# Attention scores as eight narrow products instead of two wide ones, and a score exponential without its bias operand

## The chip, the cores and the metric

The kernel runs on one core of a Trainium2 chip. The metric is the device time of one execution in microseconds (us). TensorE is called PE below (PEld its weight loads), VectorE DVE, ScalarE ACT, GpSimd POOL, and the sync engine, which issues most transfers, SP.

## The reference

The input is four images of 128 channels by 4096 tokens. Two layers are computed for each image (cut to what matters here; `conv1x1` adds a bias and applies a leaky ReLU):

```python
# layer 0: attention over 4096 x 4096 token pairs, 64 channels deep
e1, e2 = conv1x1(gn(x), w1), conv1x1(gn(x), w2)       # 64 x 4096 each
asm    = conv1x1(gn(x), wa)                           # 128 x 4096
score  = softmax(einsum('nci,ncj->nij', e1, e2), axis=2)
x      = x + einsum('nij,ncj->nci', score, asm)

# layer 1: additive attention, lower triangle only
t      = tokens(x)
s      = einsum('bija,a->bij', tanh(f[:, :, None] + g[:, None] + b1), w2) + b2[0]
e      = exp(s) * tril(ones, -1)
t      = t + einsum('bij,bjh->bih', e / (e.sum(-1, keepdims=True) + 1e-10), ln(t))
# then an expert layer: gate, top 8 tokens per expert, two small products, scatter back
```

Multiplying every `e` of a row by the same factor leaves `e / sum` unchanged if the 1e-10 is multiplied by it too.

## The kernel before

Everything is float32. A planner (`Order`, `plan`) lists the work as stages with estimated spans, lays them out greedily in time for PE, ACT, DVE, POOL and SP, and so fixes each engine's instruction order before the kernel is built. A change to a stage's estimated span can change that order. At run time the engines are tied by semaphores only. Names of stages that matter:

- Layer 0, for each image b. `Ea` and `Ev` make e1 (tile e1_twice, held twice, on partitions 0 to 63 and 64 to 127), e2 (tile e2_and_minus_max, two halves of tokens on the two partition halves) and asm. `M` (lines 1058 to 1074) multiplies a block of 128 query tokens with 1024 key tokens into two PSUM banks, 128 times per image, and DVE takes the row maxima (line 1357). Two M's are in flight: M(m) waits for the maxima of M(m-2).
- `QK` (lines 972 to 984) makes the same scores transposed, 256 keys by 512 queries in two banks (4 and 5); DVE subtracts the maximum (line 1381), ACT exponentiates 128x1024 in place (`EX`, line 913), `PV` multiplies with asm (helper `columns`, lines 940 to 945), POOL sums the probabilities. There are 128 QK per image. QK waits until DVE has used the previous one. The score banks are single-buffered.
- Layer 1. ACT computes tanh of 128x2048 or less (`T`, line 896), PE reduces four of them into 512-column score tiles (`TR`, line 959), ACT takes `E` = exp(score + b2) (line 908), `C` multiplies with the tokens (again `columns`), DVE and POOL accumulate. `FAa` (line 1245) adds 1e-10 to the denominator.
- In every image after the first, layer 0 of the image runs beside layer 1 of the image before it.

The array is used in different shapes. `columns` and TR issue four products of 128 rows by 32 columns to four column groups, which run side by side. QK and M issue two products of 64 rows by 128 columns to the two row halves, which also run side by side. Each float32 product appears in the trace as two MATMUL records, each behind its own LDWEIGHTS record.

Of the kernel before, what the change touches and what calls it, by code (L numbers as in the profile page):

```python
# [8 lines left out]
BLK = 128  # L9
# [60 lines left out]
class Order:  # L70
# [18 lines left out]
    def put(self, eng, kind, a, span, behind, rank, late=0.0, ring=None):  # L89
        me = (eng, kind) + a  # L90
        assert me not in self.stages, me
        self.stages[me] = (span, [x for x in behind if x is not None], rank, late)
        if ring:
            self.ring[me] = ring
        return me
# [107 lines left out]
def max_banks(b, m):  # L203

    return (4 + 2 * (m % 2)) if b else 2 * (m % 2)
# [7 lines left out]
def plan():  # L213
# [36 lines left out]
    for i, (n, t) in enumerate(es):  # L250
        x = blocks[n]
        w = (CHUNK - x.off(t)) / CHUNK
        behind = [("PE", "TR", 4 * n + 3, t), prior_e]
        if i >= NEB:
            behind += [("PE", "C") + es[i - NEB], ("POOL", "D") + es[i - NEB]]
        prior_e = put("ACT", "E", (n, t), 0.19 + 0.43 * w, behind, 1)
        done = [prior_e]
        if t == x.diag:
            done.append(put("DVE", "K", (n, t), 0.3, [prior_e], 0))
        put("PE", "C", (n, t), 0.02 + 0.86 * w, done, 3)  # L260
        behind = [("PE", "C", n, t)]
        if x.before[t] is not None:
            behind.append(("DVE", "C", x.before[t], t))
            if x.first:
                y = blocks[x.before[t]]
                behind.append(("DVE", "FAd", y.b, y.s, t))
        put("DVE", "C", (n, t), 0.05 + 0.6 * w, behind, 1)
        behind = list(done)
        if x.before[t] is not None:
            behind.append(("POOL", "D", x.before[t], t))  # L270
            if x.first:
                y = blocks[x.before[t]]
                behind.append(("PE", "FAa", y.b, y.s, t))
        put("POOL", "D", (n, t), 0.05 + 1.25 * w, behind, 2)
# [208 lines left out]
def hybrid_kernel(nc, x, pack, sel, wg, b1all, b2all, out, y1_dram, y2_dram, p_dram, eo_dram):  # L483
# [8 lines left out]
    with ctx:  # L492
        def sb(name, shape):
            return ctx.enter_context(nc.sbuf_tensor(name, shape, f32))

        def sem(name):
            return ctx.enter_context(nc.semaphore(name))
# [30 lines left out]
        TOP = sb("top_values", [EXP, 8])  # L528
        GM = sb("gate_chunk_max", [EXP, NCH])
        PL = sb("pooled", [128, EXP, BATCH])  # L530

        XTB = XP[:, 0:SUP].rearrange("p (i c) -> p i c", c=128)
        PROB = XP[:, SUP:TOK].rearrange("p (a u q) -> p a u q", a=2, u=2)
# [44 lines left out]
        def pk(k, rows=128):  # L578
            a, z = _AT[k]
            return PK[0:rows, a:z]  # L580
# [37 lines left out]
        s_acc = sem("context_added")  # L618
        s_ds = sem("exp_summed")
        s_y2 = sem("context_residual_added")  # L620
        s_gm = sem("gate_chunk_max_ready")
        s_lx = sem("gate_max_ready")
        s_le = sem("gate_exp_ready")
# [258 lines left out]
        @block.scalar  # L882
        def _(act):
            act.wait_ge(s_const, 16)
            act.wait_ge(s_ones, 2)

            def T(R, k):
                blk, g = blocks[R // 4], R % 4
                if k == 0 and R >= 2:
                    act.wait_ge(s_tr, at["tr", (R - 2, PER - 1)])  # L890
                if blk.first and g == 0 and k == 0:

                    act.wait_ge(s_wf, at["wf", ("L5", blk.b, PER * blk.s + PER - 1)])
                q = blk.start(k, g)
                kg = 16 * blk.jb + 4 * k + g
                nc.scalar.activation(S[:, 4 * (R % 2) + k, q:SUP], F[:, SUP * blk.s + q:SUP * blk.s + SUP], ACT.Tanh,  # L896
                                     bias=keypart(blk.b, kg, kg + 1)).then_inc(s_th, 1)

            def E(n, t):
                blk, e = blocks[n], o.es[n, t]  # L900
                off = blk.off(t)
                act.wait_ge(s_tr, at["tr", (4 * n + 3, t)])
                if e >= NEB:

                    old = es[e - NEB]
                    act.wait_ge(s_cx, at["c", old])
                    act.wait_ge(s_ds, at["ds", old])
                nc.scalar.activation(EB[:, e % NEB, off:CHUNK], PS[:, t, off:CHUNK], ACT.Exp, bias=pk("b2")).then_inc(s_ex, 1)  # L908

            def EX(P):  # L910
                act.wait_ge(s_sm, P + 1)
                z = PROBS[P % NPB]
                nc.scalar.activation(z, z, ACT.Exp).then_inc(s_pe, 1)  # L913

            def g6(b):
                act.wait_ge(s_lx, b + 1)
                nc.scalar.activation(LOG, LOG, ACT.Exp, bias=SM[0:EXP, 9:10], accum_out=SM[0:EXP, 10:11]).then_inc(s_le, 1)

            play("ACT", {"T": T, "E": E, "EX": EX, "g6": g6})
            for g in range(GRP):  # L920
                act.wait_ge(s_h, g + 1)
                if g >= 2:

                    act.wait_ge(s_ht, g - 1)
                nc.scalar.activation(HS[g % 2], PS[:, g % 2, :], ACT.Gelu).then_inc(s_g, 1)

            act.wait_ge(s_oc, GRP)
            eo_v = eo_dram.rearrange("b (g q) o -> q b g o", q=4)
            for q in range(4):
                act.dma_start(eo_v[q], ES[32 * q:32 * q + BATCH, :, :]).then_inc(s_eo, 16)  # L930
            act.wait_ge(s_eo, 64)
            for u in range(2):
                act.dma_start(EO[EXP * u:EXP * u + EXP, :, :], eo_dram.rearrange("b e o -> e b o")).then_inc(s_eol, 16)

        @block.tensor
        def _(pe):
# [3 lines left out]
            def columns(y, w, z, start=True, stop=True):  # L940
# [3 lines left out]
                    last = mm(y[h, :], w[:, h], z, start=start, stop=stop, skip_group_check=True)  # L944
                return last

            def TR(R, t):
                blk, g = blocks[R // 4], R % 4
                if R == 0 and t == 0:

                    pe.wait_ge(s_mxd, NPAIR)
                    pe.wait_ge(s_wf, at["wf", ("L5", 0, PER - 1)])
                pe.wait_ge(s_th, 4 * R + 4)
                if g == 0 and blk.before[t] is not None:

                    pe.wait_ge(s_acc, at["acc", (blk.before[t], t)])
                off = blk.off(t)
                for k in range(UNITS):
                    last = mm(PS[32 * k:32 * k + 32, t, off:CHUNK], w2k[:, g, :],  # L959
                              S[:, 4 * (R % 2) + k, CHUNK * t + off:CHUNK * t + CHUNK], start=(g == 0), stop=(g == 3))  # L960
                last.then_inc(s_tr, 1)
# [10 lines left out]
            def QK(P):  # L972
                cc, p = P // PPC, P % PPC
                b, c = cc // NCH, cc % NCH
                if P % (NCH * PPC) == 0:

                    pe.wait_ge(s_mxd, NPAIR * b + NPAIR if b else 1)
                if P:
                    pe.wait_ge(s_sm, P)
                for u in range(2):  # L980
                    h = slice(HALF * u, HALF * u + HALF)
                    last = mm(PS[:, 4 + u, :], E2P[h, BLK * p:BLK * p + BLK], E1[h, CHUNK * c:CHUNK * c + CHUNK],  # L982
                              start=True, stop=True)
                last.then_inc(s_qk, 1)

            def PV(P):
                cc, p = P // PPC, P % PPC
# [70 lines left out]
            def M(b, m):  # L1058
                ib, h = m // (NCH // 2), m % (NCH // 2)
                if m == 0:  # L1060
                    for key in (("Ev", b, NCH - 1),) + tuple(x[1:] for x in max_free(b)):
                        pe.wait_ge(s_wf, at["wf", key])
                    if b:

                        pe.wait_ge(s_pe, NCH * b * PPC)
                        pe.wait_ge(s_pvc, NCH * b)
                if m >= 2:
                    pe.wait_ge(s_mxd, NPAIR * b + m - 1)
                i = max_banks(b, m)
                for u in range(2):  # L1070
                    z = slice(HALF * u, HALF * u + HALF)
                    last = mm(PS[:, i + u, :], E1[z, BLK * ib:BLK * ib + BLK], E2P[z, CHUNK * h:CHUNK * h + CHUNK],  # L1072
                              start=True, stop=True)
                last.then_inc(s_mxq, 1)

            def M1_(b, i):
                y = fill_waits(pe, ("M1", b, i))
# [108 lines left out]
        def _(dve):  # L1186
# [54 lines left out]
            def FAa(b, s, t):  # L1241
                y = filled(dve, ("FAa", b, s, t))
                if b + s + t:
                    dve.wait_ge(s_y2, NCH * b + PER * s + t)
                v.tensor_scalar(RD[:, :], y, DEN_EPS, None, ALU.add).then_inc(s_wf, 1)

            def FAb(b, s, t):
                dve.wait_ge(s_wf, at["wf", ("FAa", b, s, t)])
# [180 lines left out]
            def g12(b, t):  # L1429
                dve.wait_ge(s_plm, b + 1)  # L1430
                v.tensor_copy(PL[:, :, b:b + 1], PS[:, 4, 0:EXP][:, :, None]).then_inc(s_pl, 1)

            dve.wait_ge(s_const, 16)
            play("DVE", {"K": K, "C": C, "M0": M0, "F1": F1, "F2a": F2a, "F2b": F2b, "F3": F3, "FAa": FAa, "FAb": FAb, "FAc": FAc,
                  "FAd": FAd, "L1": L1, "L2": L2, "L3": L3, "L4": L4, "L5": L5, "G1": G1, "G2": G2, "G3": G3, "G4": G4,
                  "Ea": Ea, "Ev": Ev, "M": M, "M1": M1_, "SM": SM_, "g1": g1, "g2": g2, "g3": g3, "g4": g4, "g5": g5, "g5c": g5c,
# [82 lines left out]
```

## Time and profile before

| | us |
|---|---|
| median of 3 runs (5626.51 to 5635.45) | 5635.01 |
| the profiled execution | 5644.24 |
| its span, first to last instruction | 5642.1 |
| PE busy | 5018.4 (89%) |
| ACT busy | 4944.3 (88%) |
| DVE busy | 2650.0 (47%) |
| POOL busy | 2019.8 (36%) |

The granted TensorE clock of the execution was 0.950 of full speed on average, and 1.00 in most stretches between 100 and 4700 us. PE's busy time overstates its work, since a matmul's end is modelled and its tail lies over the next one. A view that is grouped by line (for instance line 982) shows all instructions that this line issued.

### The profile page before, as it was taken

How to read it: one execution, taken by the hardware profiler on the slowest of the kernel's cores; microseconds unless marked ns; L12 is line 12 of the kernel's file. 1: busy time of each engine (PE TensorE's matmuls, PEld its weight loads, DVE VectorE, ACT ScalarE, POOL GpSimd, SP SyncE). 2: the span in 40 equal slices, each digit the busy share in tenths (PEclk: the TensorE clock that was granted, in tenths of full speed). 3: DMA queues.
4: the chain of work that ended last, by engine and by line, in shares of the span. 5: the costliest groups of instructions: out<-in, count | busy, mean ns of one | idle time of the engine just before them, and what ended most of it. 6: DMA issues, size and time to landing. Idle time of an engine off the chain costs nothing.

```text
span 5642.1 us, 91535 instructions
## 1 busy us (share of the span) xinstructions
PE 5018.4 (89%) x38551; PEld 1556.1 (28%) x38551; DVE 2650.0 (47%) x3558; ACT 4944.3 (88%) x4186; POOL 2019.8 (36%) x1643
## 2 busy tenths in 40 slices
PE   6999989999999979999999988999999976666657
PEld 2323322222233332222333332222333321111113
DVE  8864556544454566544454566544444560000142
ACT  0139999999999989999999989999999999999960
POOL 1475521135555411135565411135555511111110
PEclk8999999999999979999999979999999998888977
DMA  0000000000000010000000010000000010000028
GB/s 30 12 20 5 16 28 1 1 9 12 10 16 11 29 33 1 1 8 12 10 16 10 22 40 1 1 9 10 12 11 16 18 48 1 1 1 1 6 108 292
DMA packets 39496, 125.27 MB, mean 22 GB/s; under 512 B 4464, under 2 KB 5424, under 8 KB 31984
## 3 DMA queue, kind: packets, MB, share of 16 engines
q1 hardware_dynamic: 38272, 119.03, 6.3%
q8 instruction: 305, 5.00, 0.4%
q14 instruction: 103, 0.84, 0.0%
q10 hardware_dynamic: 816, 0.39, 0.0%
HBM read 89.85 MB, written 29.56 MB: 21 GB/s over the span
## 4 chain that ended last, share of the span: by engine, by line
PE 66%; ACT 19%; DVE 8%; issue 5%; POOL 1%; DMA 0%; ACTq 0%; DVEq 0%; POOLq 0%; SPq 0%
PE ps L959 24%; PE ps L944 21%; ACT tanh_slots L896 17%; PE ps L982 9%; PE ps L1072 7%; DVE row_max_parts L1357 3%; PE ps L1033 1%; PE ps L1119 1%; ACT exp_scores L908 1%; PE ps L1010 1%; PE ps L1027 1%; DVE e_and_minus_max L1344 0%; ACT _tokens_second_and_probs L913 0%; PE ps L1135 0%; DVE _tokens_second_and_probs L1381 0%
## 5 line engine op out<-in xcount | busy, mean ns | idle before, releaser
L896 ACT ACTIVATE tanh_slots<-query_part,key_part 128x2048 f32<-128x2048 f32 (+41 forms) x3072 | 4144.5, 1426 | 75.3 <-PE ps L959 74.0
L959 PE MATMUL ps<-tanh_slots,packed 128*32 128x512 f32 (+2 forms) x18432 | 2101.0, 593 | 368.1 <-ACT tanh_slots L896 340.8
L851 POOL TENSOR_TENSOR context_and_exp_sums<-context_and_exp_sums,exp_scores 128x512 f32<-128x512 f32 (+3 forms) x544 | 640.2, 1197 | 1934.0 <-ACT exp_scores L908 1452.7
L959 PEld LDWEIGHTS ps<-tanh_slots,packed 128*32 128x32 f32 x18432 | 569.8, 115 | 1771.6 <-issue 977.5
L1357 DVE TENSOR_REDUCE row_max_parts<-ps 128x1 f32<-128x1024 f32 x512 | 608.2, 1220 | 335.7 <-PE ps L1072 320.7
L1381 DVE TENSOR_TENSOR _tokens_second_and_probs<-ps,e_and_minus_max 128x1024 f32<-128x1024 f32 x342 | 417.3, 1220 | 707.8 <-PE ps L982 386.6
L1217 DVE TENSOR_TENSOR context_and_exp_sums<-context_and_exp_sums,ps 128x512 f32<-128x512 f32 (+3 forms) x544 | 342.1, 637 | 754.5 <-PE ps L944 752.4
L944 PE MATMUL ps<-_tokens_second_and_probs,asm_tokens 128*32 128x512 f32 x5472 | 650.1, 596 | 1.3 <-ACT _tokens_second_and_probs L913 1.3
L865 POOL TENSOR_TENSOR conv_prob_sums<-conv_prob_sums,_tokens_second_and_probs 128x512 f32<-128x512 f32 x320 | 413.8, 1293 | 624.6 <-ACT _tokens_second_and_probs L913 621.9
L1072 PE MATMUL ps<-e_and_minus_max,e_twice 64*128 64x512 f32 x2048 | 536.9, 625 | 65.2 <-DVE row_max_parts L1357 58.1
L982 PE MATMUL ps<-e_twice,e_and_minus_max 64*128 64x512 f32 x2048 | 575.5, 639 | 12.4 <-DVE _tokens_second_and_probs L1381 5.5
L913 ACT ACTIVATE _tokens_second_and_probs<-_tokens_second_and_probs 128x1024 f32<-128x1024 f32 x342 | 359.4, 1051 | 176.1 <-DVE _tokens_second_and_probs L1381 173.4
L867 POOL TENSOR_TENSOR conv_prob_sums<-conv_prob_sums,_tokens_second_and_probs 128x512 f32<-128x512 f32 x320 | 414.5, 1295 | 25.1
L908 ACT ACTIVATE exp_scores<-ps,packed 128x512 f32<-128x512 f32 (+3 forms) x576 | 359.8, 644 | 61.8 <-PE ps L959 58.6
L944 PE MATMUL ps<-exp_scores,normed_tokens_first 128*32 128x512 f32 (+3 forms) x3328 | 377.8, 580 | 16.2 <-DVE exp_scores L1201 12.9
L1381 DVE TENSOR_TENSOR probs_third<-ps,e_and_minus_max 128x1024 f32<-128x1024 f32 x170 | 207.4, 1220 | 348.7 <-PE ps L982 183.2
L944 PE MATMUL ps<-probs_third,asm_tokens 128*32 128x512 f32 x2720 | 325.4, 596 | 0.0
L865 POOL TENSOR_TENSOR conv_prob_sums<-conv_prob_sums,probs_third 128x512 f32<-128x512 f32 x160 | 207.0, 1294 | 328.7 <-ACT probs_third L913 327.1
L1072 PEld LDWEIGHTS ps<-e_and_minus_max,e_twice 64*128 64x128 f32 x2048 | 168.1, 186 | 426.3 <-DVE row_max_parts L1357 244.8
L982 PEld LDWEIGHTS ps<-e_twice,e_and_minus_max 64*128 64x128 f32 x2048 | 156.1, 184 | 419.9 <-issue 237.1
L944 PEld LDWEIGHTS ps<-_tokens_second_and_probs,asm_tokens 128*32 128x32 f32 x5472 | 156.5, 109 | 415.1 <-issue 378.9
L913 ACT ACTIVATE probs_third<-probs_third 128x1024 f32<-128x1024 f32 x170 | 178.6, 1051 | 94.0 <-DVE probs_third L1381 92.8
(163 smaller groups left out, 2693.8 us busy)
## 6 DMA issues: line engine op xcount, KB each, us to landing
y_scratch<-residual_chunks SPq DMA_DIRECT2D x64, 256.0 KB, 2.0
tanh_slots<-in_wg SPq DMA_DIRECT2D x16, 1024.0 KB, 11.1
residual_chunks<-y_scratch SPq DMA_DIRECT2D x63, 256.0 KB, 2.8
residual_chunks<-in_x SPq DMA_DIRECT2D x32, 256.0 KB, 2.7
e_and_minus_max<-p_scratch SPq DMA_DIRECT2D x32, 256.0 KB, 3.3
query_part<-in_x SPq DMA_DIRECT2D x4, 1024.0 KB, 5.0
normed_tokens_first<-in_x SPq DMA_DIRECT2D x4, 1024.0 KB, 7.1
p_scratch<-e_twice SPq DMA_DIRECT2D x4, 1024.0 KB, 6.7
```

Of the source, the lines that this page charges most:

```text
L851: pool.tensor_tensor(dst, dst, src, ALU.add).then_inc(s_ds, 1)
L865: pool.tensor_tensor(dst, dst, src[:, 0, :], ALU.add).then_inc(s_pt1, 1)
L867: pool.tensor_tensor(dst, dst, src[:, 1, :], ALU.add).then_inc(s_ps, 1)
L896: nc.scalar.activation(S[:, 4 * (R % 2) + k, q:SUP], F[:, SUP * blk.s + q:SUP * blk.s + SUP], ACT.Tanh, bias=keypart(blk.b, kg, kg + 1)).t ...
L908: nc.scalar.activation(EB[:, e % NEB, off:CHUNK], PS[:, t, off:CHUNK], ACT.Exp, bias=pk("b2")).then_inc(s_ex, 1)
L913: nc.scalar.activation(z, z, ACT.Exp).then_inc(s_pe, 1)
L944: last = mm(y[h, :], w[:, h], z, start=start, stop=stop, skip_group_check=True)
L959: last = mm(PS[32 * k:32 * k + 32, t, off:CHUNK], w2k[:, g, :], S[:, 4 * (R % 2) + k, CHUNK * t + off:CHUNK * t + CHUNK], start=(g == 0), ...
L982: last = mm(PS[:, 4 + u, :], E2P[h, BLK * p:BLK * p + BLK], E1[h, CHUNK * c:CHUNK * c + CHUNK], start=True, stop=True)
L1072: last = mm(PS[:, i + u, :], E1[z, BLK * ib:BLK * ib + BLK], E2P[z, CHUNK * h:CHUNK * h + CHUNK], start=True, stop=True)
L1357: v.tensor_reduce(MX[:, ib, h:h + 1], PS[:, i:i + 2, :].rearrange("p a b -> p (a b)"), AXX, ALU.max)\
L1381: v.tensor_tensor(PROBS[P % NPB], PS[:, 4:6, :], NMB[:, cc % NBC, None, :].to_broadcast([128, 2, CHUNK]), ALU.add).then_inc(s_sm, 1)
```

## The change

QK and M each issue eight products of 64 rows by 32 columns (four column groups in each row half) with the same operands and the same two PSUM banks. The score exponential loses its bias operand, so that every e lacks the factor exp(b2); the 1e-10 of the denominator is multiplied with exp(-b2), which ACT and DVE compute once at the start, before DVE's first other instruction. The planner's span for E goes from 0.19 to 0.10 us plus the part that grows with width.

```diff
-        prior_e = put("ACT", "E", (n, t), 0.19 + 0.43 * w, behind, 1)
+        prior_e = put("ACT", "E", (n, t), 0.10 + 0.43 * w, behind, 1)
...
+        EPS = sb("context_epsilon", [128, 2])
+        s_eps = sem("context_epsilon_ready")
...
             act.wait_ge(s_const, 16)
             act.wait_ge(s_ones, 2)
+            nc.scalar.activation(EPS[:, 0:1], pk("b2"), ACT.Exp, scale=-1.0).then_inc(s_eps, 1)
...
-                nc.scalar.activation(EB[:, e % NEB, off:CHUNK], PS[:, t, off:CHUNK], ACT.Exp, bias=pk("b2")).then_inc(s_ex, 1)
+                nc.scalar.activation(EB[:, e % NEB, off:CHUNK], PS[:, t, off:CHUNK], ACT.Exp).then_inc(s_ex, 1)
...
+            def narrow(bank, w, z):
+
+                for j in range(4):
+                    h = slice(32 * j, 32 * j + 32)
+                    for u in range(2):
+                        k = slice(HALF * u, HALF * u + HALF)
+                        last = mm(PS[h, bank + u, :], w[k, h], z[k, :], start=True, stop=True, skip_group_check=True)
+                return last
...
-                for u in range(2):
-                    h = slice(HALF * u, HALF * u + HALF)
-                    last = mm(PS[:, 4 + u, :], E2P[h, BLK * p:BLK * p + BLK], E1[h, CHUNK * c:CHUNK * c + CHUNK],
-                              start=True, stop=True)
-                last.then_inc(s_qk, 1)
+                narrow(4, E2P[:, BLK * p:BLK * p + BLK], E1[:, CHUNK * c:CHUNK * c + CHUNK]).then_inc(s_qk, 1)
...
-                i = max_banks(b, m)
-                for u in range(2):
-                    z = slice(HALF * u, HALF * u + HALF)
-                    last = mm(PS[:, i + u, :], E1[z, BLK * ib:BLK * ib + BLK], E2P[z, CHUNK * h:CHUNK * h + CHUNK],
-                              start=True, stop=True)
-                last.then_inc(s_mxq, 1)
+                narrow(max_banks(b, m), E1[:, BLK * ib:BLK * ib + BLK], E2P[:, CHUNK * h:CHUNK * h + CHUNK]).then_inc(s_mxq, 1)
...
-                v.tensor_scalar(RD[:, :], y, DEN_EPS, None, ALU.add).then_inc(s_wf, 1)
+                v.tensor_scalar(RD[:, :], y, EPS[:, 1:2], None, ALU.add).then_inc(s_wf, 1)
...
             dve.wait_ge(s_const, 16)
+            dve.wait_ge(s_eps, 1)
+            link(v.tensor_scalar(EPS[:, 1:2], EPS[:, 0:1], DEN_EPS, None, ALU.mult))
```

## Rows read from the trace of the kernel before

**Rows 1.** The page, the chain that ended last: share of each engine.
```profile
PE 66%; ACT 19%; DVE 8%; issue 5%; POOL 1%; DMA 0%; ACTq 0%; DVEq 0%; POOLq 0%; SPq 0%
```
**Rows 2.** Stretches: window, length, busy PE, PEld, DVE, ACT, POOL, clock, DMA share, GB/s.
```profile
132.00:434.00 302.00, 299.12 (x1879) 93.97 (x1875) 225.77 (x245) 74.19 (x71) 176.52 (x140) 1.00 0.05 15
...
800.00:1200.00 400.00, 367.25 (x2521) 110.76 (x2521) 238.56 (x262) 394.70 (x242) 60.63 (x49) 0.99 0.01 1
1200.00:1900.00 700.00, 696.62 (x5774) 210.28 (x5778) 312.12 (x394) 683.21 (x604) 403.39 (x324) 1.00 0.04 13
...
4700.00:5460.00 760.00, 500.38 (x3822) 126.37 (x3822) 97.25 (x174) 727.95 (x565) 118.14 (x98) 0.87 0.01 4
```
**Rows 3.** Stretches, QK alone (line 982): window, length, PE busy, PEld busy.
```profile
132.00:434.00 302.00, 75.51 (x276) 22.66 (x276) 1.00 0.05 15
434.00:4450.00 4016.00, 491.12 (x1740) 130.94 (x1740) 0.98 0.04 13
```
**Rows 4.** Timeline of PE: start, length, engine, line, operation, shape, count.
```profile
1703.22 1.92 PE L944 MATMUL ps<-probs_third,asm_tokens 128*32 128x512 f32 x16
1705.07 1.13 PE L982 MATMUL ps<-e_twice,e_and_minus_max 64*128 64x512 f32 x4
1706.13 0.64 PE L944 MATMUL ps<-exp_scores,_tokens_second_and_probs 128*32 128x256 f32 x8
```
**Rows 5.** Timeline of PE's weight loads in the first of those stages.
```profile
1703.67 0.13 PEld L944 LDWEIGHTS ps<-probs_third,asm_tokens 128*32 128x32 f32 x4 [0.30 <-issue]
1704.10 0.13 PEld L944 LDWEIGHTS ps<-probs_third,asm_tokens 128*32 128x32 f32 x4 [0.30 <-issue]
```
**Rows 6.** Weight loads by line, shortest/median/longest ns: QK, and PV in `columns`.
```profile
L982 PEld LDWEIGHTS ps<-e_twice,e_and_minus_max x2048: 182/186/187, 74.1 to 4465.7; 64*128 64x128 f32 x187
L944 PEld LDWEIGHTS ps<-_tokens_second_and_probs,asm_tokens x5472: 106/110/110, 125.3 to 4478.7; 128*32 128x32 f32 x196
```
**Rows 7.** Timeline of PE, from 64-row products to 128-row transposes of equal column width.
```profile
232.63 1.88 PE L1072 MATMUL ps<-e_and_minus_max,e_twice 64*128 64x512 f32 x8
...
234.44 0.66 PE L1010 MATMUL ps<-packed,residual_chunks 128*128 128x128 f32 x4
```
**Rows 8.** Timeline of PE, the expert layer's second product: 32 short narrow matmuls.
```profile
5539.73 1.06 PE L1158 MATMUL ps<-tanh_slots,tmp_high 128*4 128x128 f32 x32
```
**Rows 9.** Groups by line and shape of ACT: count, busy us, mean ns.
```profile
L896 ACT ACTIVATE tanh_slots<-query_part,key_part 128x2048 f32<-128x2048 f32 x1032 | 1973.6, 1993 | 5.2 <-PE ps L959 4.9
L913 ACT ACTIVATE _tokens_second_and_probs<-_tokens_second_and_probs 128x1024 f32<-128x1024 f32 x342 | 359.4, 1051 | 176.1 <-DVE _tokens_second_and_probs L1381 173.4
L908 ACT ACTIVATE exp_scores<-ps,packed 128x512 f32<-128x512 f32 x480 | 317.4, 680 | 48.7 <-PE ps L959 46.1
...
L896 ACT ACTIVATE tanh_slots<-query_part,key_part 128x1536 f32<-128x1536 f32 x8 | 12.5, 1563 | 0.0
```
**Rows 10.** Stretches, the score exponential alone (line 908): window, length, ACT busy (count).
```profile
800.00:1200.00 400.00, 32.38 (x48) 0.99 0.01 1
1200.00:1900.00 700.00, 45.27 (x75) 1.00 0.04 13
...
434.00:5460.00 5026.00, 359.80 (x576) 0.96 0.04 12
```
**Rows 11.** Timeline of ACT at the end of one block of layer 1, late in the kernel.
```profile
4813.12 0.67 ACT L908 ACTIVATE exp_scores<-ps,packed 128x512 f32<-128x512 f32 x1
4814.77 0.69 ACT L908 ACTIVATE exp_scores<-ps,packed 128x512 f32<-128x512 f32 x1 [0.98 <-PE ps L959]
4815.93 0.69 ACT L908 ACTIVATE exp_scores<-ps,packed 128x512 f32<-128x512 f32 x1 [0.47 <-PE ps L959]
4816.51 1.99 ACT L896 ACTIVATE tanh_slots<-query_part,key_part 128x2048 f32<-128x2048 f32 x1
```
**Rows 12.** Timeline of POOL, DVE and ACT at the start of the kernel.
```profile
1.03 13.75 POOL L831 MEMSET tanh_slots<- 128x16384 f32 x1
...
10.82 2.47 DVE L1310 BATCH_NORM_STATS2 channel_stats<-query_part 128x6 f32<-128x512 f32 x4 [10.82 <-DMA normed_tokens_first<-in_x]
...
122.87 1.28 ACT L913 ACT_TABLE_LOAD   x1 [122.87 <-DVE _tokens_second_and_probs L1381]
```

## The prediction

> **What bounds the kernel now.** I read the chain that ended last first: two thirds of it are PE, a fifth ACT [rows 1]. Then the busy time by stretch. From 132 to 434 us PE is busy for 299 of 302 us and ACT for 74: PE alone bounds. In the conv stretches (434-700, 1200-1900, 2450-3200 and 3750-4450, 2416 us in all) QK and PV of one image run beside tanh of another; of 700 us PE is busy 697 and ACT 683, so both are full and ACT has 2.4% to spare. In the three stretches with row maxima beside tanh (800-1200, 2150-2450, 3420-3750, 1030 us) ACT is busy 395 of 400 us. In the last 760 us ACT has 728, PE 500 [rows 2]. So a gain on PE alone is worth its full size only before 434 us; in the conv stretches it is worth at most what ACT has to spare plus what ACT itself gains. A gain on ACT counts in the rest.
>
> **What a wide product costs.** The timeline of PE shows PV (16 matmuls), QK (4) and C, with starts at 1703.22, 1705.07 and 1706.13 [rows 4]. Groups of four column matmuls start 0.43 apart [rows 5] (0.427 from 4 x 0.427 = 1.71), so PV streams 1.71 us and QK, two passes over 512 columns, 0.854. QK takes 1706.13 - 1705.07 = 1.06: 0.21 us more than it streams. A load of 64x128 weights takes 186 ns, one of 128x32 takes 110 [rows 6]: the rest of each is latency that the next one does not pay. In PV the same overhead shows as 1.85 - 1.71 = 0.14, in which the same wait at a change of shape and one narrow load lie. The 0.07 between 0.21 and 0.14 is close to the 76 ns between the loads. I take 0.08 us as the difference of an exposed load.
>
> **Part 1, narrow products.** Removed: one exposed wide load, for a narrow one, -0.076 to -0.08 us for each QK or M that comes after a change of shape. Streaming stays 0.854 us if all eight run side by side, as the four of PV and the two of QK do. Added: six more product starts before the last of the group runs. Four loads of 110 ns together take 0.13 us [rows 5], so a next one starts after some 7 ns; the last of eight starts 6 x 6.6 = 0.039 us later than the last of two, and the change of shape that follows waits for it. Net -0.041 us. The bounds: -0.08 if the late last product costs nothing, -0.02 if a next one starts after 10 ns rather than 7, and above zero if eight don't overlap fully (rivals). I take -0.041, since both its terms are read from neighbouring rows. The change of shape itself stays: between M (64x128) and transposes (128x128), where only the rows change, the transposes start 234.44 - 232.63 = 1.81 us after eight matmuls that stream 4 x 0.427 = 1.71 [rows 7], so 0.10 us goes there too. 128x32 and 64x32 differ in rows just as these do.
> How many are exposed: QK in the conv stretches and shortly beyond them are 1740 / 4 = 435, and their mean PE busy is 491.12 / 435 = 1.13 us [rows 3], which is that of the QK just read [rows 4], so all are exposed. Before 434 us there are 276 / 4 = 69 QK [rows 3]; M's mostly follow one another or a QK, so I count 69 entries there. 435 x 0.041 = 17.8 us and 69 x 0.041 = 2.8 us. ACT has to follow in the conv stretches: 17.8 of 2416 us is 0.7%, and it has 2.4% to spare [rows 2] even without part 2. In the row-maximum stretches ACT bounds, and PE's gain is cover for part 2. From 70 to 132 us M is paced by DVE's maxima: nothing there.
>
> **Part 2, exponential without bias.** Tanh with a bias operand takes 1993 ns for 2048 elements and 1563 for 1536, so 0.84 ns each and 273 fixed; EX, without bias, 1051 - 1024 x 0.84 = 191 fixed; E, with bias and reading PSUM, 680 - 512 x 0.84 = 250 [rows 9]. The bias operand is worth 273 - 191 = 82 ns by tanh against EX, 250 - 191 = 59 by E against EX. I take 85, the first one rounded up, since those two differ in the bias but not in the memory that they read; 59 is kept as the low bound. The Trainium skill (ScalarE: Activation LUTs, What ACT_TABLE_LOAD costs) states about 93 ns for each such operand; by that the 576 E's would be 54 us rather than 49. The trace agrees with it within 11 ns by the larger of its two readings.
> Not all of it arrives. At the end of a block four E's follow four TR's: the second and third wait 0.98 and 0.47 us for PE [rows 11]. What is saved on the first two is waited away, and what is saved on the third and on the fourth, which follows a tanh, is kept: half, 0.0425 us for each E. 48 E's in 400 us [rows 10] make 124 in the row-maximum stretches: -5.3 us. 75 in 700 us make 259 in the conv stretches, where PE bounds and they are cover only: 0. The remaining 576 - 124 - 259 = 193: -8.2 us. If all is kept and ACT bounds everywhere, 317 x 0.085 = 27 us; if 59 ns are halved, 9. FAa gets a pointer for its constant on 32 instructions of DVE, which is busy 47% of the span; nothing.
>
> **Part 3, the start.** DVE's first instruction ran at 10.82 us, released by a transfer; POOL's memset of the tanh slots ends at 1.03 + 13.75 = 14.78 [rows 12]. ACT waits for that memset already, but had nothing to do until 122.87. Now DVE waits for ACT: memset 14.78, table load 1.28, a tiny exponential of about 0.2 (the fixed part above), semaphores and a tiny DVE instruction of about 0.3: DVE's statistics start near 16.6, 5.8 us later. Behind that wait stands all of DVE's queue, and group statistics, e1, e2 and the row maxima hang on it. The table load at 122.87, which was waited for, falls away: -1.3. Net +4.5 us. Bounds: +3.2 (load done ahead of the wait) and +6.
>
> **Sum.** +4.5 - 2.8 - 17.8 - 5.3 - 8.2 = -29.6 us. The profiled execution takes 5644.2 (span 5642.1), the median of the runs is 9.2 us lower at 5635.0. Forecast for the median: 5605. With the bounds: at 0.08 per product and everything of E kept, +3.2 - 5.5 - 34.8 - 10.5 - 16.4 = -64, 5571; at 0.02 per product and 59 ns halved, +6 - 1.4 - 8.7 - 3.7 - 5.7 = -13.5, 5621.
>
> **Rivals.** (a) No wait at the change of shape between 128x32 and 64x32. Then each QK saves some 0.2 us more. PE would gain 85 us in the conv stretches, but ACT limits it to 2.4% of 2416, 58 us, and what E gives there: 5605 - 50 = 5555. Rows 7 speak against it. Chance 0.07.
> (b) The new order eats the gain. The planner sees shorter E's and lays all engines out anew; with single-buffered score banks and in-order queues one badly placed wait of 0.5 us in each of the some sixty blocks of layer 1 is 30 us. Nothing in the trace tells its sign. Time 5635, within 11 us. Chance 0.18.
> (c) Slower: eight narrow products don't run side by side, or PE cannot feed them. A product of 8 now is 16 matmuls and 16 loads instead of 4 and 4. It decides from the point where the stream grows by 0.041 us, 5% of 0.854. If the two row halves went one after the other, each product would cost 0.81 us more: 504 x 0.81 = 410 us on PE's path and part of the 374 late M's on top, about 6100 us. The trace has no product in eight parts. Against it: 32 matmuls with their loads, in four column groups, took 1.06 us including the last one's tail [rows 8], 33 ns each, so 16 would be fed in 0.53 us, below 0.854. The Trainium skill (TensorE: Matmul & The Clock Gate, "Wait - 56ns, not 53.3ns?") states that without hardware decoding the sequencer spends about 62 ns on each matmul; by that 16 would take 0.99 us, 0.14 over the stream, and the time would be about 5670. The 33 ns above speak against that here. Chance 0.13.
>
> **How the numbers follow.** Forecast with its own range 5571 to 5621: 0.62. (a) 0.07, (b) 0.18, (c) 0.13. 0.2% of the time, 11 us, is about what a measurement can tell from no change. Faster by more: 0.60 of the forecast, (a), and a little of (b): 0.69. Same: 0.02 and most of (b): 0.18. Slower: (c): 0.13. The range of 8 in 10 takes in the forecast and (b): 5568 to 5646; (a) and (c) are left out, 0.20.
>
> **What would show it.** After: a QK between column products takes 1.02 us from its start to that of the next stage, not 1.06, and 0.98 if the late last start is free; its loads 110 ns, not 186; the gap at the change of shape unchanged. E of 512 columns takes about 595 ns, the waits for PE before the second and third grow. DVE starts at about 16.6 us. I am wrong if QK's matmuls start more than 0.43 us apart between the passes, or if ACT's waits grow in the conv stretches by more than E shrinks.

## The result and the profile after

| | before | after |
|---|---|---|
| median, us (4 runs each) | 5633.78 | 5562.07 |
| profiled execution, us (span) | 5644.24 (5642.1) | 5560.79 (5558.8) |
| PE busy, us | 5018.4 | 4966.9 |
| ACT busy, us | 4944.3 | 4878.4 |
| mean granted clock | 0.950 | 0.953 |

The ratio is 0.9874, with a 95% interval of 0.9861 to 0.9886: 72 us faster, where 30 were forecast and 5568 was the low end of the range. Line numbers have moved: the narrow products are line 956, TR 971, `columns` 947, tanh 899, E 911.

The single instructions that I had priced came out as priced. The timeline of PE after, as in [rows 4] (start, length, engine, line, shape, count):

```profile
1700.78 1.93 PE L947 MATMUL ps<-probs_third,asm_tokens 128*32 128x512 f32 x16
1702.63 1.09 PE L956 MATMUL ps<-e_twice,e_and_minus_max 64*32 64x512 f32 x16
1703.65 1.92 PE L947 MATMUL ps<-_tokens_second_and_probs,asm_tokens 128*32 128x512 f32 x16
1705.51 1.09 PE L956 MATMUL ps<-e_twice,e_and_minus_max 64*32 64x512 f32 x16
1706.53 1.07 PE L947 MATMUL ps<-context_and_exp_sums,ones 128*32 128x512 f32 x8
```

A QK takes 1703.65 - 1702.63 = 1.02 us to the start of the next stage, where it took 1.06. PV before it takes 1.85 as before, so the wait at the change of shape is what it was. Each product of 512 columns streams for 0.43 us in each of its two passes, so 16 matmul records in 1.02 us mean that all eight products run side by side. The loads of QK by line (shortest, median, longest ns), against 186 in [rows 6]:

```profile
L956 PEld LDWEIGHTS ps<-e_twice,e_and_minus_max x8192: 102/105/173, 79.9 to 4431.8; 64*32 64x32 f32 x200
```

E by shape, against [rows 9], and ACT and DVE at the start, against [rows 12]:

```profile
L911 ACT ACTIVATE exp_scores<-ps 128x512 f32<-128x512 f32 x480 | 268.7, 590 | 31.1 <-PE ps L971 27.4 <-issue 0.7
```
```profile
14.86 1.28 ACT L888 ACT_TABLE_LOAD   x1 [14.86 <-POOL tanh_slots L833]
16.16 0.20 ACT L888 ACTIVATE context_epsilon<-packed 128x1 f32<-128x1 f32 x1
16.47 0.15 DVE L1438 TENSOR_SCALAR context_epsilon<-context_epsilon 128x1 f32<-128x1 f32 x1 [16.47 <-ACT context_epsilon L888]
16.66 2.47 DVE L1313 BATCH_NORM_STATS2 channel_stats<-query_part 128x6 f32<-128x512 f32 x4
```

E takes 590 ns, not 680 (595 forecast), and DVE's statistics start at 16.66 us (16.6 forecast). The other 42 us of 72 must lie in something that no single instruction shows. The new planner span had given PE, ACT, DVE and POOL another order, so I first took the change apart into its three parts: order, exponential, products.

### The profile page after: what moved, and what is told of

It reads as the page before. It is cut to its first block and busy times, and to the rows that moved or that the text cites. A ratio compares the mean times of both kernels' runs of the same rounds, so it can differ in the third digit from the quotient of the medians.

```text
span 5558.8 us, 116112 instructions
## 1 busy us (share of the span) xinstructions
PE 4966.9 (89%) x50839; PEld 1449.1 (26%) x50839; DVE 2669.8 (48%) x3559; ACT 4878.4 (88%) x4187; POOL 2022.1 (36%) x1643
## 5 line engine op out<-in xcount | busy, mean ns | idle before, releaser
L971 PE MATMUL ps<-tanh_slots,packed 128*32 128x512 f32 (+2 forms) x18432 | 2078.1, 588 | 339.2 <-ACT tanh_slots L899 299.9
L956 PE MATMUL ps<-e_and_minus_max,e_twice 64*32 64x512 f32 x8192 | 526.7, 600 | 67.8 <-DVE row_max_parts L1360 59.6
L956 PE MATMUL ps<-e_twice,e_and_minus_max 64*32 64x512 f32 x8192 | 557.5, 601 | 6.7 <-DVE _tokens_second_and_probs L1384 4.5
L911 ACT ACTIVATE exp_scores<-ps 128x512 f32<-128x512 f32 (+3 forms) x576 | 302.1, 553 | 37.0 <-PE ps L971 33.1
L867 POOL TENSOR_TENSOR conv_prob_sums<-conv_prob_sums,probs_third 128x512 f32<-128x512 f32 x160 | 206.6, 1291 | 332.4 <-ACT probs_third L916 331.1
L956 PEld LDWEIGHTS ps<-e_and_minus_max,e_twice 64*32 64x32 f32 x8192 | 112.8, 106 | 460.7 <-DVE row_max_parts L1360 258.9
L869 POOL TENSOR_TENSOR conv_prob_sums<-conv_prob_sums,probs_third 128x512 f32<-128x512 f32 x160 | 208.1, 1301 | 12.6
```

The lines of the kernel that those rows point to most:

```text
L867: pool.tensor_tensor(dst, dst, src[:, 0, :], ALU.add).then_inc(s_pt1, 1)
L869: pool.tensor_tensor(dst, dst, src[:, 1, :], ALU.add).then_inc(s_ps, 1)
L956: last = mm(PS[h, bank + u, :], w[k, h], z[k, :], start=True, stop=True, skip_group_check=True)
```

## Experiments: the three parts, one by one

Each kernel was compared with the kernel before on the same chip. e1 to e4:

```diff
# e1: the kernel before, order alone
-        prior_e = put("ACT", "E", (n, t), 0.19 + 0.43 * w, behind, 1)
+        prior_e = put("ACT", "E", (n, t), 0.10 + 0.43 * w, behind, 1)
# e2: the kernel before, exponential alone (and the epsilon at the start)
-  ... PS[:, t, off:CHUNK], ACT.Exp, bias=pk("b2")).then_inc(s_ex, 1)
+  ... PS[:, t, off:CHUNK], ACT.Exp).then_inc(s_ex, 1)
# e3: the kernel before, QK and M through narrow(...) alone
# e4: the changed kernel in the old order
-        prior_e = put("ACT", "E", (n, t), 0.10 + 0.43 * w, behind, 1)
+        prior_e = put("ACT", "E", (n, t), 0.19 + 0.43 * w, behind, 1)
```

e1: 

> The kernel before with the planner's span of E at 0.10 instead of 0.19 and nothing else, so that only the order of instructions changes. Theory A (the new order carries what my sum lacks, some 50 us): 5580 to 5595 us, ratio about 0.991. Theory B (the order is neutral, and the exponential without bias gives its whole 0.1 us in each of 576 places): within 10 us of before, ratio 0.998 to 1.002. Theory C (order and exponential fit each other; the order alone plans with a time that ACT does not keep): slower, 5640 to 5660.

e2: 

> The kernel before with the exponential without bias (and the epsilon at the start), in the old order and with wide products. Theory A: half of the saving is waited away, -29 + 4.5 us or so, 5610. Theory B: all of it arrives, -58 + 4.5: 5580. Theory C: part arrives, 5600 to 5615, since the old order has the engines wait where it was laid out for the longer E.

e3: 

> The kernel before with the eight narrow products, old order, bias kept. By my prediction -21 us, 5613. Theory B: the products give little where ACT is full, less than 10 us. If the products give 40 us or more, the missing gain lies here, and my 0.041 us per product undercounts what hangs on it (DVE's subtraction and EX start earlier too).

e4: 

> The changed kernel with the planner's span of E back at 0.19: narrow products and no bias in the old order. My prediction's sum, which knew no change of order: 5605. Theory A: 5600 to 5610, so that 40 to 50 us are the order's. Theory B: 5562, as the changed kernel. Theory C: between, 5575 to 5595.

e5 is the changed kernel with `bias=pk("b2")` and the plain 1e-10 back, e6 the changed kernel with the two loops over u of the kernel before in QK and M.

e5: 

> The changed kernel with the bias operand kept on the exponential: narrow products in the new order. If the order (0.9930 alone) and the products (0.9965 alone) are independent: 0.9895, about 5586 where before is 5645. If the products give nothing once the order has moved work out of the stretches in which PE is full: 0.993, 5605.

e6: 

> The changed kernel with the wide products back: exponential without bias in the new order. If order (0.9930) and exponential (0.9931) are independent: 0.986, about 5566, as fast as the changed kernel (0.9874), so that the narrow products add nothing there. If the products are worth their 20 us here too: 0.991, 5594. The granted clock in the last 950 us will say which part is the clock's.

| kernel | order | no bias | narrow | ratio to before (95%) |
|---|---|---|---|---|
| e1 | new | | | 0.9930 (0.9912 to 0.9948) |
| e2 | | yes | | 0.9931 (0.9908 to 0.9955) |
| e3 | | | yes | 0.9965 (0.9951 to 0.9979) |
| e4 | | yes | yes | 0.9959 (0.9946 to 0.9972) |
| e5 | new | | yes | 0.9940 (0.9917 to 0.9964) |
| e6 | new | yes | | 0.9914 (0.9898 to 0.9931) |
| changed | new | yes | yes | 0.9874 (0.9861 to 0.9886) |

e3, the products alone, is my term (-20 us measured, -2.8 - 17.8 forecast). e1, the order alone, gives 40 us for which the sum had nothing. In the old order both edits together (e4) gain 0.41%, 23 us: near the 30 of my sum, which knew no new order. So theory A holds for the order. But the parts don't add up: e2 alone gains 0.69%, and adding the products to it (e4) makes it no faster. Neither A, B nor C foresaw that. The table has all eight combinations, so each part can be read four times, by what it adds to what is there already. The gains, in per cent of the time before:

| part | added to the kernel before | added to one other part | added to both others |
|---|---|---|---|
| order | 0.70 (e1) | 0.17 (to e2), 0.25 (to e3) | 0.85 (to e4) |
| no bias | 0.69 (e2) | 0.16 (to e1), 0.06 (to e3) | 0.66 (to e5) |
| narrow | 0.35 (e3) | -0.10 (to e1), -0.28 (to e2) | 0.40 (to e6) |

Each difference of two kernels carries an uncertainty of some 0.2 to 0.3%. So e5 came out near the second value that was expected of it (0.993, not 0.9895), and e6 at the second of its own (0.991, not 0.986).

The stretches show part of the reason. I cut one profiled execution of each kernel at the same tanh's (number 0, 150, 400, 767, 900 and so on), and grouped the pieces: those in which the granted clock of the kernel before was 0.99 or more (the conv stretches, seven pieces), and the rest (three pieces with row maxima and image change, and the last stretch). Sums in us, each piece rounded to 1:

| | before | e1 | e2 | e3 | e4 | e5 | e6 | changed |
|---|---|---|---|---|---|---|---|---|
| full clock | 2911 | 2876 | 2902 | 2891 | 2892 | 2869 | 2867 | 2854 |
| rest | 2113 | 2099 | 2065 | 2125 | 2115 | 2095 | 2097 | 2088 |

Where the clock is full, order gives 35, exponential 9 and products 20, in sum 64, and all three together 57. Read in the four ways of the table above, the order takes 22 to 38 us off these pieces, the products 7 to 20, the exponential -1 to 15: here the least that the order gives is more than the most that another part gives. In the rest, the same edits give anything from -48 to +12, and the order there -14, +32, -30 and -27. These are two different things, and I took them in turn.

## What the new order does

Here is one image's worth of pieces (tanh 400 to 767, to 900, to 1160) of the kernel before and of e1, all engines: window, length, busy time of PE, PEld, DVE, ACT, POOL, clock, DMA share, GB/s.

```profile
1083.00:1710.00 627.00, 613.73 (x4945) 181.29 (x4946) 281.07 (x327) 610.95 (x530) 319.57 (x255) 1.00 0.03 11
1710.00:1954.00 244.00, 238.39 (x2030) 76.80 (x2030) 121.78 (x205) 242.33 (x201) 125.45 (x105) 1.00 0.05 16
1954.00:2347.00 393.00, 342.99 (x2372) 115.64 (x2370) 244.81 (x335) 362.35 (x307) 56.46 (x50) 0.91 0.05 16
```
```profile
1085.00:1698.00 613.00, 601.50 (x4847) 177.46 (x4849) 281.22 (x326) 602.84 (x525) 307.05 (x245) 1.00 0.04 11
1698.00:1945.00 247.00, 245.34 (x2087) 75.36 (x2079) 111.83 (x148) 245.77 (x204) 133.34 (x111) 1.00 0.03 11
1945.00:2334.00 389.00, 340.20 (x2422) 116.94 (x2422) 259.37 (x395) 362.75 (x308) 61.88 (x55) 0.94 0.07 20
```

The first piece, full of PE work, loses 98 matmuls and is 14 us shorter; PE's busy time in it falls by 12. The second gains 57 matmuls for 3 us, since PE had room there (238 of 244 busy, now 245 of 247), and DVE has 57 instructions fewer. The third gains 50 matmuls and 60 DVE instructions, and is no longer. Line 913 alone (EX, window, length, busy, count), then line 1278 alone (the normalisation of tokens, of the gate in the main), each for the kernel before and for e1:

```profile
1083.00:1710.00 627.00, 97.59 (x93) 1.00 0.03 11
1710.00:1954.00 244.00, 36.77 (x35) 1.00 0.05 16
```
```profile
1085.00:1698.00 613.00, 92.68 (x88) 1.00 0.04 11
1698.00:1945.00 247.00, 42.15 (x40) 1.00 0.03 11
```
```profile
1710.00:1954.00 244.00, 9.47 (x28) 1.00 0.05 16
1954.00:2347.00 393.00, 6.69 (x20) 0.91 0.05 16
```
```profile
1698.00:1945.00 247.00, 4.09 (x12) 1.00 0.03 11
1945.00:2334.00 389.00, 12.05 (x36) 0.94 0.07 20
```

Five of the first piece's 93 EX moved from the first piece into the second, and the gate's normalisation moved from the second into the third. Layer 1's tanh's run ahead: in the new order the last EX of the second image stands behind 888 tanh's, in the old one behind 865. Work of PE left the stretches that PE bounds for those in which it waits. If that is the mechanism, it can be pushed. e10, e11 and e13 are the changed kernel with another planner span, e14 the kernel before with 0.07:

```diff
-        prior_e = put("ACT", "E", (n, t), 0.10 + 0.43 * w, behind, 1)
+        prior_e = put("ACT", "E", (n, t), 0.07 + 0.43 * w, behind, 1)   # e10; 0.13 in e11, 0.04 in e13
```

e10: 

> The changed kernel with the planner's span of E at 0.07 instead of 0.10. Theory A (a shorter planned E lets the planner put tanh ahead and moves layer 0's last stages out of the stretches in which PE is full into the next, so more of it is faster still): in the plan the last QK of the second image stands behind 904 tanh's, not 888 (865 at 0.19); 5540 to 5560. Theory D (each order is a throw of the dice): anywhere between 5550 and 5630.

e11: 

> The same with 0.13: the last QK of the second image stands behind 883 tanh's. Theory A: close to the changed kernel, 5560 to 5580. Theory D: anywhere between 5550 and 5630.

e13: 

> The changed kernel with the planner's span of E at 0.04: the last QK of the second image stands behind 907 tanh's (904 at 0.07, 888 at 0.10). Theory A: about as 0.07, 5525 to 5545. Theory D: anywhere.

e14: 

> The kernel before (bias, wide products) with the planner's span of E at 0.07 and nothing else. Theory A: more than e1's 0.9930, by as much as 0.07 gained over 0.10 in the changed kernel (0.9806 to 0.9874, 0.007): 0.986, about 5565. Rival: the later layer 0 only pays with the faster E and the narrow products, 0.993 or above.

| span of E in the planner | tanh's ahead of the second image's last EX | ratio, exponential and products changed | ratio, neither changed |
|---|---|---|---|
| 0.19 | 865 | 0.9959 (e4) | 1 |
| 0.13 | 883 | 0.9859 (e11) | |
| 0.10 | 888 | 0.9874 (changed) | 0.9930 (e1) |
| 0.07 | 904 | 0.9806 (0.9788 to 0.9823) (e10) | 0.9890 (0.9871 to 0.9909) (e14) |
| 0.04 | 907 | 0.9828 (0.9813 to 0.9843) (e13) | |

The later layer 0 is laid against the tanh's, the faster, in both columns, with 0.10 and 0.13 as well as 0.04 and 0.07 too close together to tell apart. That leaves three levels, and a throw of the dice (theory D) would put three levels in this order one time in six; the second column uses the same orders and is no independent throw. The pieces at full clock say it more sharply: from 0.10 to 0.07 they shrink from 2854 to 2839 us (e10) and from 2876 to 2863 (e14). e14 gained less than expected, 0.9890 where 0.986 was.

Is the faster plan simply the more accurate one? The planner's spans run from one start to the next: it plans a tanh of 2048 elements with 1.90 us, and tanh's follow one another every 1.89 us, though each takes 1.99. So E is to be read in the same way, from its start to that of the tanh behind it, in the kernel before and in the changed one:

```profile
4818.40 0.68 ACT L908 ACTIVATE exp_scores<-ps,packed 128x512 f32<-128x512 f32 x1
4818.97 7.67 ACT L896 ACTIVATE tanh_slots<-query_part,key_part 128x2048 f32<-128x2048 f32 x4
```
```profile
4820.91 0.59 ACT L911 ACTIVATE exp_scores<-ps 128x512 f32<-128x512 f32 x1
4821.39 28.48 ACT L899 ACTIVATE tanh_slots<-query_part,key_part 128x2048 f32<-128x2048 f32 x15
```

E takes 0.57 us of ACT's time before and 0.48 after. For the changed kernel the plans of 0.50 (a span of 0.07) and 0.47 (0.04) are nearer to that than 0.53 (0.10). For the kernel before they are not: 0.53 is nearer to 0.57 than 0.50 is, and yet 0.07 (e14) is the faster. So accuracy alone does not explain the order of the times.

## What the granted clock does

In the last stretch (tanh 2430 to the end) e2 and e4 run the same code in the same order, and neither has a narrow product there. One row each of all engines, for e2, e4 and the changed kernel:

```profile
4482.00:5406.00 924.00, 635.06 (x4952) 175.20 (x4948) 198.68 (x401) 893.48 (x760) 150.07 (x132) 0.89 0.03 10
```
```profile
4488.00:5444.00 956.00, 661.63 (x4972) 187.38 (x4968) 200.35 (x406) 897.18 (x763) 152.28 (x132) 0.85 0.03 10
```
```profile
4445.00:5379.00 934.00, 647.24 (x5012) 187.24 (x5008) 214.90 (x446) 893.88 (x760) 153.66 (x134) 0.88 0.04 11
```

32 us between the first two, with ACT's work equal within 4 and the clock at 0.89 against 0.85, a mixture of the 2.4 and 1.2 GHz levels. A block's end in e4, ACT's timeline:

```profile
4800.11 0.60 ACT L911 ACTIVATE exp_scores<-ps 128x512 f32<-128x512 f32 x1 [0.16 <-PE ps L971]
4801.72 0.60 ACT L911 ACTIVATE exp_scores<-ps 128x512 f32<-128x512 f32 x1 [1.01 <-PE ps L971]
4802.58 0.60 ACT L911 ACTIVATE exp_scores<-ps 128x512 f32<-128x512 f32 x1 [0.26 <-PE ps L971]
4803.07 2.01 ACT L899 ACTIVATE tanh_slots<-query_part,key_part 128x2048 f32<-128x2048 f32 x1
```

E waits for TR, and here the 32 matmuls of the four TR's before these E's take 5.25 us, where they take 3.64 in e7, below. If the low clock is the cause, PE must be kept busy while it waits for tanh. e7 does that to e4, e8 to the changed kernel:

```diff
                 last.then_inc(s_tr, 1)
+                if t == PER - 1 and g < 3 and done[0] == PPC * NCH * BATCH:   # the last PV is issued
+                    if copied[0]:
+                        pe.wait_ge(s_pl, copied[0])
+                        copied[0] = 0
+                    for _ in range(max(1, 6 * len(blk.ts) // PER)):
+                        columns(PS[:, 4, 256:512], ONES[:, :], pk("w1b")[:, 0:256])
```

e7: 

> e4 (narrow, no bias, old order) plus idle work: once the last PV is issued, PE does up to 6 small column products into an unused bank after three of four tanh groups, in time in which it waits for tanh. Theory clock (what differs between e2's and e4's last stretches, 924 and 956 us with the same instructions, is the TensorE clock granted there, 0.89 and 0.85): the clock goes to 1.0 there, E's wait less for TR, the last stretch falls to 925 us or less, the whole to about 5590. Theory no clock: the added products only take PE time, same or slower, 5625 to 5650.

e8: 

> The same idle work in the changed kernel. Theory clock: its last stretch (934 us at 0.88) falls to 910 to 920, the whole to about 5540 to 5550, faster than both. Theory no clock: 5562 to 5590.

In e7 some idle products fall between the accumulating products of g12 on the same bank, so that its output is not the reference's; in e8 none does. The instructions of e7 are otherwise those of e4. Its last stretch, and a block's end:

```profile
4480.00:5409.00 929.00, 783.35 (x9043) 300.80 (x9045) 201.89 (x412) 894.77 (x761) 150.80 (x132) 0.97 0.04 11
```
```profile
4793.11 1.70 ACT L911 ACTIVATE exp_scores<-ps 128x512 f32<-128x512 f32 x3
4794.70 1.99 ACT L899 ACTIVATE tanh_slots<-query_part,key_part 128x2048 f32<-128x2048 f32 x1
4796.60 0.59 ACT L911 ACTIVATE exp_scores<-ps 128x512 f32<-128x512 f32 x1
```

The clock is 0.97, the stretch 929 us instead of 956, and three E's run without a wait between them. What ACT waits for, from 4700 to 5300 us, in e4 and in e7 (total us, times, longest):

```profile
ACT exp_scores L911 <- PE ps L971: 22.6, 30, 1.2
```
```profile
ACT exp_scores L911 <- PE ps L973: 0.8, 5, 0.2
```

In the same 600 us the thirteen kernels without idle products have 5.8 to 22.6 us of such waits (the kernel before 21.2, e2 8.6, the changed kernel 9.2), and the four with them (e7, e8, e12, e15) at most 0.8. So the waits at a block's end are the clock's. They don't follow its mean: e2 and e9 both have 0.87 in these 600 us, with 8.6 and 21.4 us of waits. What counts is whether the clock is low at a block's end.

The same instructions as in e4, plus some 4070 matmul records that nobody needs (9043 - 4972), take 27 us less. Both kernels gained less than expected (925 us or less for this stretch of e7 and 910 to 920 for that of e8). By ratio e7 is at 0.9950 (0.9935 to 0.9965) against e4's 0.9959 (0.9946 to 0.9972), with intervals that overlap, so that the totals do not show it; the stretch and the waits do. The last stretch of e2, at 924 us, is no longer than that of e7, so the idle products may cost a few us themselves. e8 is at 0.9867 (0.9853 to 0.9882) against 0.9874, its last stretch at 926 us against 934, clock 0.98; the changed kernel had already had a better clock there (0.88) than e4.

What makes the clock differ between e2 and e4 in the first place stays open: PE is busy 635 and 662 us of the stretch, but the second number may be the low clock's own effect. Since e1 to e6 were each profiled once, the differences of up to 48 us in the rest of the stretches are in part those of single executions: the five runs of e2 alone lie between 5588 and 5625 us, and the profiled one is the fastest.

## The start, and all together

```diff
# e9: the wait for the epsilon from DVE's first instruction to the first FAa
             def FAa(b, s, t):
+                if b + s + t == 0:
+                    dve.wait_ge(s_eps, 1)
+                    link(v.tensor_scalar(EPS[:, 1:2], EPS[:, 0:1], DEN_EPS, None, ALU.mult))
...
             dve.wait_ge(s_const, 16)
-            dve.wait_ge(s_eps, 1)
-            link(v.tensor_scalar(EPS[:, 1:2], EPS[:, 0:1], DEN_EPS, None, ALU.mult))
```

e12 is the changed kernel with e8's and e9's edits, e15 that with a span of 0.07.

e9: 

> The changed kernel with DVE's wait for the epsilon moved from its first instruction to the first FAa (nothing else). The start's delay is 5.8 us and hangs whole on the path, the later table load is saved either way: 5562 - 5.8 = 5556 us, ratio to the changed kernel 0.999. Rival: the few us are taken up by ACT, which bounds later: no difference.

e12: 

> The changed kernel with both: idle column products in the last stretch (e8, -6 us or none) and the late wait for the epsilon (-5.8 us). If both hold: 5550 us, 0.998 of the changed kernel and the fastest so far. Rival: they share one gain, 5556.

e15: 

> The changed kernel with the idle products in the last stretch, the late epsilon and the span of 0.07. If all add: 0.9825 x 0.9806 / 0.9874 = 0.9757, about 5505. Rival: the order has already taken what the idle products gave, 0.980.

e9: 0.9853 (0.9826 to 0.9880). Its runs spread over 29 us, so the ratio can't show 6 us. Its first tanh starts at 431 us, where that of the changed kernel starts at 437: the 5.8 us arrive there. After that, in the profiled execution, the last stretch took 951 us at a clock of 0.87, which hides them. e12: 0.9825 (0.9808 to 0.9841), better than 0.9874 by more than the intervals, and by more than the 12 us expected. e15: 5516.1 us, 0.9799 (0.9783 to 0.9815). Its median is the lowest of all kernels, but its ratio overlaps that of e10 (0.9806), whose runs were made beside other runs of the kernel before (5644.99 us, not 5629.89). On the same chip and beside the same runs as e13 (5532.9 us, the span of 0.04) it is 17 us faster, and the runs of the two don't overlap. The 0.9757 of a full sum was not reached. The runs of e12 and e15 lie within 4 us of each other, but so do those of e13, which has no idle products; whether a clock that is held up also evens out the runs is not shown.

## Why the prediction was wrong

Point by point, by its own steps:

- **What bounds.** Right in the main: with exponential and products together in the old order (e4) the stretches with PE and ACT both full gained 19 us, where 17.8 was forecast. The exponential alone (e2) gained 9 us there, though, where the sum had 0.
- **Part 1, products.** Right for the single QK (1.02 us against 1.06) and for the products alone (e3, -20 us against -20.6). Beside the other parts their worth in the totals runs from -0.40% to +0.28%, which the sum had as one number. The change of shape stayed, so rival (a) is out, and eight products run side by side, so rival (c) is out.
- **Part 2, exponential.** The instruction was right: 590 ns against 595 forecast, 57.7 us less of ACT. The fixed part of E is now 590 - 512 x 0.84 = 160 ns, 31 less than EX's 191; E reads PSUM and EX does not, so the second reading, 59, held a difference of 31 ns that is not the bias operand's. The first, 82, was near the measured 680 - 590 = 90 ns. The Trainium skill (ScalarE: Activation LUTs, What ACT_TABLE_LOAD costs) has about 93 ns for such an operand, and this trace agrees within 3. "Half, 0.0425 us for each E" was read at a block whose end met a low clock. At the low clock e4 gained nothing in the rest of the stretches (2115 us against 2113, one execution each), and with idle products (e7) E's follow without a wait. I had read [rows 11] as the price of the order, and it was the price of a clock that another execution need not have. How much of the 90 ns arrives when there is no wait, no pair of runs isolates.
- **Part 3, the start.** Right: 16.66 us. The first tanh starts at 434 us before, 439 in e2 (+4.5 forecast), 432 in e3 (-2.8) and 437 in the changed kernel, and e9 gives 6 us back.
- **The sum.** It has no term for the new order. This is the step that failed: rival (b) said "Nothing in the trace tells its sign", and then priced it as a loss that eats the gain. Order alone gives 0.70%, 40 us (e1), and 72 - 30 = 42 us were missing. That the two agree so closely is partly luck, as the parts don't add: on top of the other two edits the order is worth 0.85%, 48 us, and those two give 23, not 30. Between the profiled executions of e4 and the changed kernel, 66 us of span, 38 lie in the pieces at full clock, where the order moved work, and 22 in the last stretch, where ACT's work is the same within 4 us and the clock is 0.88 instead of 0.85. The first is shown by the pieces and the scan of spans; that the second belongs to the order, and not to the execution, is not shown. The sign of the first could have been argued: the stretches before were PE-full (613.7 of 627) and those behind were not (343 of 393, [rows 2] for their like), and a shorter E in the plan makes room on ACT for tanh's, which go ahead of layer 0's last stages. The planner's own list, 865 and 888 tanh's ahead of the last EX, is there before the kernel is built. Its size could not have been had from that.

With e1's 40 us in the sum the forecast would have been some 5565, but they were known only after e1 had run.

## What to carry to other kernels

When a change touches an estimate from which a planner makes an order, the order is a part of the change of its own and needs a term of its own: find which stretch is full and which has room, and ask in which direction the estimate moves work. It is also worth scanning by itself: here 0.07 beat 0.10 by 0.7% with exponential and products changed, and by 0.4% without. When two parts of a change share engines, measure each beside the others too: alone and together they are not worth the same. Where a stretch waits on another engine and the granted clock is below full, look at what the critical engine waits for: idle products may be cheaper than the waits. They must not fall into a bank in which a sum is open (e7).

## What the runs showed of the hardware

- Eight products of 64x32 by 512 columns run side by side in 0.85 us of stream plus 0.17 us of waits and load. Feeding them does not limit: the 16 weight loads of the QK at 1702.63 all lie within 0.18 us (timeline of PE's weight loads of the changed kernel):

```profile
1702.63 0.18 PEld L956 LDWEIGHTS ps<-e_twice,e_and_minus_max 64*32 64x32 f32 x16 [0.84 <-issue]
```

  The Trainium skill's 62 ns for each matmul without hardware decoding (TensorE: Matmul & The Clock Gate, "Wait — 56ns, not 53.3ns?") would make 0.99 us for the 16 matmuls, which is still under the 1.02 us that a QK takes, so a QK between column products does not decide it. Without a change of shape it would show: from 145.34 to 148.97 us of the changed kernel M, QK and M follow one another, 64 matmuls in 3.63 us, 57 ns each, where 62 would make 3.97. The trace is against that figure as a bound here, unless some of these matmuls had been made ready while the products before them ran.
- Same code, same order, no narrow product in the stretch, ACT work within 4 us: 924 us (e2) and 956 us (e4), at a granted clock of 0.89 and 0.85. Executions of e2 lay between 5588 us (clock 0.959) and 5625 (0.953).
- In e7, matmuls that start sums of their own in columns 256 to 511 of a bank fall between matmuls that accumulate in columns 0 to 63 of it, and the output had a relative error of 0.19; in e8, the same code in an order in which none does, the output is right. That the other sum was lost is inferred from this; no run reads the sum itself.
